# Unread products around the packed weights, smaller input pieces and other orders in a three-block sequence kernel

## The edit

TensorE makes ten products of a zeroed 128x128 tile before it waits for the packed weights, and eight after the packed weights' products; nothing reads them. The first sequence's input comes in three pieces (2, 2 and 4 tiles) where it came in two of 4. In the head, other orders stand on GpSimd (tables and low parts ahead of the weights' low parts), ScalarE (casts of the weights one step later) and VectorE (the second sequence's aggregates behind the first keys). A score tile waits for each of its operands just before the product that needs it, with the low part of q last. The tail is reordered on all five queues, and its PSUM banks are given out anew. The diff, cut to its core (the rest is of the kind of the last part, and the table of banks):

```diff
@@ constants and tables of banks @@
+PIECES = ((0, 2), (2, 4), (4, 8))
...
@@ SyncE: loads, then the tail @@
-            sp.dma_start(x_in[:, 0:GT, :], x0[:, 0:GT, :]).then_inc(s_x[0], 16)
-            sp.dma_start(x_in[:, GT:TB, :], x0[:, GT:TB, :]).then_inc(s_x[1], 16)
+            for n, (lo, hi) in enumerate(PIECES):
+                sp.dma_start(x_in[:, lo:hi, :], x0[:, lo:hi, :]).then_inc(s_x[n], 16)
             sp.dma_start(rope[:, 0:N // 2], d["rope"][:, 0:N // 2]).then_inc(s_rope[0], 16)
-            sp.dma_start(x_in[:, TB:T, :], d["x"][1].rearrange("(t p) d -> p t d", p=P)).then_inc(s_x[2], 16)
+            sp.dma_start(x_in[:, TB:T, :], d["x"][1].rearrange("(t p) d -> p t d", p=P)).then_inc(s_x[3], 16)
             sp.dma_start(rope[:, N // 2:N], d["rope"][:, N // 2:N]).then_inc(s_rope[1], 16)
             sp.dma_start(mid[:, :], d["mid"]).then_inc(s_mid, 16)
...
             stream("sp", step)
-            run_Dvb(29)
             run_Dh2(27)
             run_Dout(20)
+            run_Dvb(29)
             run_Dout(21)
+            run_Dout(22)
             run_Dvb(30)
+            run_Dout(23)
             run_Dh2(28)
+            run_Dvb(31)
+            run_Dout(24)
             run_Dh2(29)
-            run_Dout(22)
-            run_Dvb(31)
-            run_Dout(23)
-            run_Dout(24)
             run_Dout(25)
             run_Dout(26)
             run_Dout(27)
@@ GpSimd: set-up, before its tail @@
             gp.wait_ge(s_zero, 3)
-            first_rstd(0, slice(0, GT))
-            first_rstd(1, slice(GT, TB))
-            first_rstd(2, slice(TB, T))
+            for n, (lo, hi) in enumerate(PIECES):
+                first_rstd(n, slice(lo, hi))
             low(1, kTl[:, group(0)], kT32[:, 0, :], kTh[:, group(0)], s_kh, s_kl[0])
+            first_rstd(3, slice(TB, T))
             gp.wait_ge(s_mid, 16)
             gp.tensor_copy(ln_gb[:, :], ln_in).then_inc(s_gb, 1)
             gp.tensor_copy(b1[:].rearrange("p l a c -> p (l a c)"), b1_in).then_inc(s_b1, 1)
@@ -624,31 +625,30 @@
                                mask32[:, n, :].unsqueeze(1).to_broadcast([P, HP, 2 * W])).then_inc(s_mask, 1)
             gp.wait_ge(s_eye, 16)
             gp.tensor_copy(eye16[:, :], eye[:, :]).then_inc(s_mask, 1)
+            gp.wait_ge(s_xpos, 16)
+            table(0, 0)
+            table(1, 0)
+            gp.wait_ge(s_kl[1], 1)
+            low(2, ql[:, group(1)], qT32[:, 1, :], qh[:, group(1)], s_qh, s_ql[1])
+            low(3, kTl[:, group(2)], kT32[:, 0, :], kTh[:, group(2)], s_kh, s_kl[2])
             for l in range(DEPTH):
                 gp.wait_ge(s_wh, l + 1)
                 for n in range(3):
                     weights_low(l, n)
-                if l == 0:
-                    gp.wait_ge(s_kl[1], 1)
-                    low(2, ql[:, group(1)], qT32[:, 1, :], qh[:, group(1)], s_qh, s_ql[1])
+            low(4, kTl[:, group(3)], kT32[:, 1, :], kTh[:, group(3)], s_kh, s_kl[3])
             gp.wait_ge(s_wh, DEPTH + 1)
             up_low(0, 0)
             up_low(0, 1)
-            low(3, kTl[:, group(2)], kT32[:, 0, :], kTh[:, group(2)], s_kh, s_kl[2])
             up_low(1, 0)
             up_low(1, 1)
             gp.wait_ge(s_wl, 10)
             gp.memset(v_own[:, R - 1, :, 0:DH], 0.0)
             gp.memset(v_own[:, :, :, DH:DH + 1], 1.0).then_inc(s_ready, 1)
             gp.memset(kT[:, :, 0:W], 0.0).then_inc(s_ready, 1)
-            gp.wait_ge(s_xpos, 16)
-            table(0, 0)
-            low(4, kTl[:, group(3)], kT32[:, 1, :], kTh[:, group(3)], s_kh, s_kl[3])
-            table(1, 0)
             low(3, ql[:, group(2)], qT32[:, 0, :], qh[:, group(2)], s_qh, s_ql[2])
+            low(4, ql[:, group(3)], qT32[:, 1, :], qh[:, group(3)], s_qh, s_ql[3])
 
             second_rstd(0)
-            low(4, ql[:, group(3)], qT32[:, 1, :], qh[:, group(3)], s_qh, s_ql[3])
             run_xs(0)
             run_xs(1)
             table(0, 1)
...
@@ ScalarE @@
                     high(j - 3, qT32, qh, s_aq, s_qh)
-                if j in (2, 3):
-                    need(act, s_wqkv[j - 2], 16)
-                    act.activation(wqkv_h[:, j - 2], wqkv[:, j - 2], ACT.Copy).then_inc(s_wh, 1)
-                if j == 4:
+                if j in (3, 4):
+                    need(act, s_wqkv[j - 3], 16)
+                    act.activation(wqkv_h[:, j - 3], wqkv[:, j - 3], ACT.Copy).then_inc(s_wh, 1)
+                if j == 5:
                     act.wait_ge(s_w1, 16)
                     act.activation(w1_h[:], w1[:], ACT.Copy).then_inc(s_wh, 1)
...
@@ VectorE @@
 
+            for n, (lo, hi) in enumerate(PIECES):
+                dve.wait_ge(s_x[n], 16)
+                for t in range(lo, hi):
+                    statistics(t)
+                aggregates(lo, hi)
             for n in range(2):
-                dve.wait_ge(s_x[n], 16)
-                for t in range(n * GT, (n + 1) * GT):
-                    statistics(t)
-                aggregates(n * GT, (n + 1) * GT)
-            for n in range(2):
-                need(dve, s_newt0, n + 1)
+                need(dve, s_newt0, n + 2)
                 normalise(n)
-            dve.wait_ge(s_x[2], 16)
+            dve.wait_ge(s_x[3], 16)
             for t in range(TB, T):
                 statistics(t)
-            aggregates(TB, T)
             dve.wait_ge(s_waT, 2)
             dve.wait_ge(s_rope[0], 16)
             keys(0, 4)
+            aggregates(TB, T)
             dve.wait_ge(s_rope[1], 16)
             keys(1, 5)
             queries(0, 6)
@@ -1194,7 +1194,7 @@
             dve.wait_ge(s_qh, 1)
             dve.tensor_tensor(ql[:, group(0)], qT32[:, 0, :], qh[:, group(0)].bitcast(F32), ALU.subtract).then_inc(s_ql[0], 1)
             values_in(0, 7)
-            need(dve, s_newt0, 3)
+            need(dve, s_newt0, 4)
             normalise(2)
             dve.wait_ge(s_zero, 3)
...
@@ TensorE @@
 
+            def load(count):
+
+                for n in range(count):
+                    pe.matmul(ps[:, 7, 0:P], x2s[:, 0, :], x2s[:, 0, :], start=True, stop=True)
+
+            pe.wait_ge(s_zero, 3)
+            load(10)
             pe.wait_ge(s_pack, 16)
             for a in range(2):
                 pe.matmul(ps[:, 0, a * P:(a + 1) * P], wa[:, a, :], turn, start=True, stop=True)
@@ -1810,6 +1817,7 @@
                     last = pe.matmul(ps[:, bank, k * P:(k + 1) * P], xnT[:, n % 2, k * P:(k + 1) * P], waT[:, 2, :], start=True, stop=True)
                 last.then_inc(s_apv, 1)
 
+            load(8)
             transposes(0, 2)
             transposes(1, 3)
             pe.wait_ge(s_waT, 1)
@@ -1822,12 +1830,16 @@
 
             def run_S(g):
                 b = bank("S", g)
-                need(pe, s_ql[g // GT], 1)
+                tile = slice(g * P, (g + 1) * P)
+                need(pe, s_qh, g // GT + 1)
                 for n in range(2):
                     half = 2 * (g // TB) + n
+                    need(pe, s_kh, half + 1)
+                    pe.matmul(ps[:, b + n, :], qh[:, tile], kTh[:, group(half)], start=True, stop=False)
                     need(pe, s_kl[half], 1)
-                    last = split3(pe, ps[:, b + n, :], qh[:, g * P:(g + 1) * P], ql[:, g * P:(g + 1) * P],
-                                  kTh[:, group(half)], kTl[:, group(half)])
+                    pe.matmul(ps[:, b + n, :], qh[:, tile], kTl[:, group(half)], start=False, stop=False)
+                    need(pe, s_ql[g // GT], 1)
+                    last = pe.matmul(ps[:, b + n, :], ql[:, tile], kTh[:, group(half)], start=False, stop=True)
                 last.then_inc(s_asc, 1)
 
             def run_T(g):
...
@@ TensorE: the beginning of the reordered tail @@
             stream("pe", step)
             pe.wait_ge(a_oTc, 27)
             run_kT(28)
+            pe.wait_ge(a_ex1, 28)
+            run_wo(26)
             pe.wait_ge(d_qTc, 29)
-            run_wo(26)
-            pe.wait_ge(a_ex1, 28)
-            run_pT1(27)
-            pe.wait_ge(d_u1, 12)
             run_up2(22)
             pe.wait_ge(d_u0, 12)
-            run_hnT(24)
-            pe.wait_ge(a_sqq, 30)
             run_hT(30)
             pe.wait_ge(a_kTc, 29)
+            run_hnT(24)
+            pe.wait_ge(d_u1, 12)
+            run_pT1(27)
+            pe.wait_ge(a_sqq, 30)
+            run_hT(31)
+            pe.wait_ge(a_pTc0, 28)
             pe.wait_ge(d_x2, 27)
             run_sc(28)
+            pe.wait_ge(a_pTc1, 28)
+            run_pv0(27)
+            pe.wait_ge(d_hTl, 31)
+            run_pv1(27)
             pe.wait_ge(d_u2, 12)
-            run_pv0(27)
+            run_w2(21)
+            pe.wait_ge(a_vc, 30)
+            run_k(30)
+            pe.wait_ge(d_on0, 28)
+            run_qT(29)
             pe.wait_ge(d_hnTl, 25)
-            run_pv1(27)
-            pe.wait_ge(a_vc, 30)
-            run_qT(29)
-            pe.wait_ge(a_pTc1, 28)
-            run_k(30)
-            pe.wait_ge(a_pTc0, 28)
-            run_w2(21)
```

(358 more changed lines are left out.)

## The computation

```python
x = x + attn(layernorm(x))            # q, k, v = x @ W.T + b; q, k turned by a rope table;
                                      # softmax(q k^T / 8) v over all 1024 tokens, width 128
y = layernorm(x)
for l in range(2):                    # x = x + ffn(layernorm(x))
    h = shift_token(y)                # upper 64 channels come from the token before
    q, k, v = split(h @ wqkv[l])      # 8 heads of 64
    q, k = rotary_xpos(l2norm(q) * qs[l], l2norm(k) * ks[l])
    y = y + local_attention(q, k, v) @ wo[l]   # windows of 64, each sees itself and the one before
    h = layernorm(shift_token(y)) * ln_g[l] + ln_b[l]
    a, g = split(h @ w1[l] + b1[l])
    y = y + (a * gelu(g)) @ w2[l] + b2[l]
x = x + y
```

## The kernel as it stood

| | before |
|---|---|
| median of three runs | 409.75 us (408.76 to 410.04) |
| the profiled execution, its own time | 408.66 us |
| its span in the profile | 406.9 us |
| TensorE (PE) busy | 394.1 us, 97% |
| VectorE (DVE) busy | 341.3 us, 84% |
| ScalarE (ACT) busy | 327.4 us, 80% |
| GpSimd (POOL) busy | 302.1 us, 74% |
| share of TensorE in the chain that ended last | 90% |

### Profiler output for the unedited kernel

The page is one execution under the profiler, slowest core; times in us unless marked ns, Lnnn a source line. Parts: engine busy times, 40 slices in busy tenths (PEclk is TensorE's granted clock), DMA queues, the critical chain, the costliest instruction groups (busy, mean ns, idle before and its releaser), DMA issues.

```text
span 406.9 us, 12228 instructions
## 1 busy us (share of the span) xinstructions
PE 394.1 (97%) x4465; PEld 349.9 (86%) x4465; DVE 341.3 (84%) x893; ACT 327.4 (80%) x693; POOL 302.1 (74%) x335
## 2 busy tenths in 40 slices
PE   4989999999999999999999999999999999999996
PEld 3668989898889989898989898989999898989886
DVE  5965669998887878989898989898898989898775
ACT  2396457788678689988989998989899989899953
POOL 2548978796585669878787878788888888899221
PEclk9999999999999999999999999999999999999999
DMA  8800001012221101212121112311111122211201
GB/s 270 359 7 0 2 19 36 2 40 55 54 46 30 39 14 36 46 42 43 41 46 42 42 40 47 64 42 41 41 43 41 41 47 52 47 45 44 45 21 40
DMA packets 29987, 20.86 MB, mean 51 GB/s; under 512 B 20342, under 2 KB 24566, under 8 KB 29800
## 3 DMA queue, kind: packets, MB, share of 16 engines
q1 hardware_dynamic: 29640, 19.69, 19.2%
q10 hardware_dynamic: 288, 0.39, 0.4%
HBM read 6.43 MB, written 1.05 MB: 18 GB/s over the span
## 4 chain that ended last, share of the span: by engine, by line
PE 90%; DVE 4%; DMA 2%; ACT 1%; issue 1%; SPq 1%; ACTq 0%; DVEq 0%
PE ps L321 10%; PE ps L323 9%; PE ps L322 9%; PE ps L1902 8%; PE ps L1926 7%; PE ps L1891 7%; PE ps L1844 7%; PE ps L1976 6%; PE ps L1984 3%; PE ps L2004 3%; PE ps L2022 3%; PE ps L1943 3%; PE ps L1918 3%; PE ps L1837 3%; PE ps L1885 3%; PE ps L1804 2%
## 5 line engine op out<-in xcount | busy, mean ns | idle before, releaser
L804 ACT ACTIVATE arena<-ps,arena,yy 128x128 f32<-128x128 f32 x256 | 93.5, 468 | 13.8 <-DVE arena L1270 13.5
L339 POOL TENSOR_TENSOR yy<-mm,minus_half 128x17 f32<-128x17 f32 (+2 forms) x36 | 100.8, 2799 | 3.0
L1252 DVE TENSOR_TENSOR arena<-ps,xtab 128x512 f32<-128x512 f32 x64 | 43.9, 685 | 6.8 <-PE ps L323 6.1
L1265 DVE TENSOR_REDUCE arena<-ps 128x4 f32<-128x512 f32 x64 | 43.2, 677 | 4.4 <-PE ps L1891 4.1
L559 POOL TENSOR_TENSOR arena<-arena 128x512 f32<-128x512 f32 x32 | 41.0, 1281 | 6.9 <-DVE arena L1255 6.5
L1255 DVE TENSOR_TENSOR arena<-ps,xtab 128x512 f32<-128x512 f32 x64 | 43.6, 681 | 0.0
L564 POOL TENSOR_TENSOR arena<-arena 128x512 f32<-128x512 f32 x32 | 40.8, 1275 | 3.6 <-DVE arena L1255 3.5
L321 PE MATMUL ps<-wqkv_h,qh 128*128 128x512 f32 x96 | 42.9, 447 | 0.0
L1404 DVE TENSOR_REDUCE mm<-arena 128x16 f32<-128x1024 f32 x32 | 38.7, 1209 | 0.4 <-ACT arena L891 0.2
L1902 PEld LDWEIGHTS ps<-arena 128*64 128x64 f32 x1024 | 32.7, 137 | 6.6 <-issue 5.7
L323 PE MATMUL ps<-wqkv_h,ql 128*128 128x512 f32 x96 | 37.9, 395 | 0.0
(11 more groups left out here) (142 smaller groups left out, 1110.1 us busy)
## 6 DMA issues: line engine op xcount, KB each, us to landing
arena<-arena SPq DMA_DIRECT2D x64, 130.0 KB, 2.4
arena<-in_wqkv SPq DMA_DIRECT2D x2, 768.0 KB, 10.3
arena<-in_xpos SPq DMA_DIRECT2D x1, 1024.0 KB, 10.6
arena<-xs SPq DMA_DIRECT2D x32, 32.0 KB
out<-x_in SPq DMA_DIRECT2D x16, 64.0 KB, 2.3
arena<-xs SPq DMA_DIRECT2D x32, 31.8 KB
arena<-x2s SPq DMA_DIRECT2D x30, 32.0 KB
arena<-x2s SPq DMA_DIRECT2D x30, 31.8 KB
```

Of the source, the lines that this page charges most:

```text
L339: gp.tensor_tensor(y, x, minus_half[:, 0:x.shape[1]], ALU.pow).then_inc(done, 1)
L804: last = act.activation(pr[:, s % 2, b, c, :], ps[:, bank("sc", g)[b], c * P:(c + 1) * P], ACT.Exp, bias=nb[:, s, b * HP + c:b * HP + c + ...
L1252: dve.tensor_tensor(qk[:, r, a, :].rearrange("p (h c) -> p h c", h=H), ps[:, b, :].rearrange("p (h c) -> p h c", h=H), xtab[:, 2 * a, row: ...
L1265: return dve.tensor_reduce(out=mx[:, s, b * HP:(b + 1) * HP], in_=ps[:, bank("sc", g)[b], :].rearrange("p (c n) -> p c n", c=HP), axis=AX. ...
```

## Forecast, written ahead of the run

TensorE was taken to wait in the head, be full from 28 us, and the end to run over the copy of v: 409.75 - 2.2 (head) - 0.7 (tail), about 406.9 us, between 403.8 and 410.2 us.

## Measured

Change in run time: -0.23%.

The changed kernel takes 408.22 us, the kernel before 409.06 us (medians of 20 executions each). The ratio is 0.9977, 95% interval 0.9968 to 0.9986: a gain of 0.94 us by the ratio (the medians differ by 0.84 us), where 2.85 us had been forecast.

What follows compares the result with a forecast made beforehand.

Steps and rivals of the forecast that it cites:

- the sum for the head: Before 28 us: slow stretch 0.45, low part of q 0.45, smaller pieces 0.3 and later casts 1.0 together win 2.2 us.
- An earlier start is carried to the end: From 28 us TensorE is full with its work unchanged, so time won in the head should last to the end.
- The slow stretch on TensorE: Before 28 us: six products at slow pace cost up to 0.95 us; unread products should bring the later pace, 0.45 counted.
- The low part of q asked for last: At the first score product, 16.33 us: two products go ahead of the low part, winning some 0.45 us.
- The smaller pieces: In the head: smaller input pieces start VectorE perhaps 0.3 us sooner.
- The casts of the weights one step later: In the head: takes away most of TensorE's 1.22 us wait for a copy on ScalarE, counted as 1.0 us.
- The tail: At the end: issuing the copy of v earlier could win up to 2.5 us; 0.7 us counted.
- The copy of v: At the end: the chain runs over this queue copy, issued at 383.20 us; the new order puts it ahead of three transfers.
- The slower way that the prediction feared: At the end: later products wait for the delayed input copy and buffer conflicts, losing 4 us, giving 411.5 us; slower 0.14.

## Review

### Why the prediction was wrong

The main cause: the change also moved the two tables that GpSimd builds for the layers, four products of 4.98 us in all, to 17.80 us, beside VectorE's normalisations of the second sequence, and two of these took 1.32 and 1.20 us where four took 1.11 us in the kernel before. In the profiled executions that put the first score maximum 0.93 us and the second 1.79 us behind the kernel before, TensorE idled 2.07 us, and its granted clock fell (means of 0.84 and 0.73 over two stretches of 4 us). With one added wait that holds the tables back until the normalisations are done, the kernel takes 405.46 us instead of 408.22 (0.9916 of the kernel before, 0.9896 to 0.9936, instead of 0.9977, 0.9968 to 0.9986); with the tables moved alone in the kernel before it takes 410.67 us, 1.5 us more than that kernel by the ratio. The fall of the clock is the smaller part: the 8 of the changed kernel's 20 executions whose mean clock reads 1.000 have a median of 407.61 us, still 2.1 us above 405.46.

- The step that failed is the sum for the head, 0.45 + 0.45 + 0.3 + 1.0 = 2.2 us. It followed TensorE and has no term for the tables, whose move was in the diff: it put their new place beside VectorE's work at nothing, without a reason. That place cost some 2.5 us (0.9977 against 0.9916), and so the changed head as a whole gave nothing: the new tail alone gains 0.31% over the kernel before, the whole change 0.23%.
- With the tables held back, the head is worth 0.53% against the new tail alone (0.9916 against 0.9969), about 2.2 us, give or take 0.9 us by the two intervals. That this equals the forecast sum is in part luck, as the terms below show.
- "An earlier start is carried to the end" was right, for either sign: the delay of 1.09 us stands unchanged from the layer steps at 116 us to those at 354 us, and with the tables held back a lead of about 2.03 us does.
- The slow stretch on TensorE, put at 0.45 us on the path, came out larger, though 0.45 is not excluded. Without the unread products the changed kernel takes 408.87 us, and by the two ratios (0.9997 and 0.9977) they are worth 0.20% or about 0.8 us, give or take 0.6 us. With the head of the kernel before, its length changes from one execution to the next: the six products took 4.01 us in the profile that the prediction read, 4.81 us in that of the new tail alone and 3.59 us in that of the tables moved alone.
- The low part of q asked for last was put at 0.45 us, and was not tried alone. The first score product began 1.07 us earlier, by all parts together. At the first maximum little of that is left even with the tables held back: it begins 0.22 us ahead of the profile before (17.95 against 18.17 us), because VectorE has the value sums and four normalisations to do first. Against the profile of the new tail alone, whose head is that of before with a longer slow stretch, it is 1.30 us ahead (19.25 us).
- The smaller pieces, put at 0.3 us, gave nothing that the runs could show. The first piece came 0.41 us earlier (4.29 against 4.70 us), but VectorE waited 0.57 us for the third, and the first normalisation began at 7.83 us against 7.28. With the tables held back, the kernel takes 405.69 us with two pieces and 405.46 with three, four executions each.
- The casts of the weights one step later, put at 1.0 us, were not tried alone either. With the tables held back, the wait of 1.22 us for ScalarE's copy is gone, and there the lead grows by 1.34 us, from 0.22 us at the third maximum to 1.56 us at the fourth. But later casts make GpSimd's low parts of the weights later too, so that the tables could not go back to their old place: with the tables there, GpSimd made the first row of the layers 0.97 us later than before while TensorE came 1.72 us earlier, TensorE waited 2.67 us for it, and the kernel took 409.73 us.
- The tail was mis-sized, and in the forecast direction: 0.7 us were counted, and alone it gains 1.27 us. The copy of v, which the forecast was about, left the chain that ends last; what each of the tail's new orders gave was not tried apart. The slower way that the prediction feared, a tail that loses 4 us, did not come.

### What to carry to other kernels

Work that is moved into an engine's idle time still has a price when the other engine of the pair VectorE and GpSimd has short operations from SBUF to SBUF on the path, as VectorE's normalisations of 0.33 us were here: look for one that lasts as long as its neighbour on the other engine, and put a wait in front of the long one. A long diff of orders is read engine by engine, and each moved block is asked what runs beside it at its new time. When undoing a part makes things worse, find the next wait before giving the theory up: here the tables had two wrong places and a right one between them. Before two profiles are compared, see how far one kernel differs from itself: the same head came 1.17 us later in another execution.

### What the runs showed of the hardware

A VectorE operation of 0.33 us (a 128x128 normalisation from SBUF to SBUF) lasted 1.20 to 1.34 us beside a GpSimd tensor product of 1.27 to 1.29 us that had begun 0.04 to 0.16 us before it, and ended within 0.1 us of it, in all six cases: two in the changed kernel, two with the tables alone moved, two without the unread products. Beside GpSimd's casts of 0.6 us the same operation took 0.63 to 0.73 us, in the kernel before already. Operations of VectorE that read PSUM kept their times: in the changed kernel a maximum took 1.21 us, a value sum 0.68 us and a query product 0.74 us beside the table products, as they did in the kernel before with GpSimd idle. The Trainium skill, on the page "SBUF — State Buffer", section "Who interferes with whom", says that VectorE in its two-port mode and GpSimd share one pair of ports, and that whoever issues first holds it for a whole instruction while the other blocks. The trace agrees on the holding: 1.32 us where 0.33 is usual, with GpSimd first in all six cases. That the normalisations ran in that mode no run here shows.

TensorE's granted clock fell to half after an idle time of 2.07 us in the profiled execution of the changed kernel, and a pair of products took 1.92 us instead of 1.02. An idle time of that size did not always bring the fall: in the profile of the tables moved alone TensorE idled 2.29 us, and the same pair behind it took 1.02 us. Over the changed kernel's 20 executions, the 12 with a mean granted clock of 0.996 have a median of 408.42 us and the 8 with 1.000 one of 407.61 us; all executions of the new tail alone (10) and of the kernel with the tables held back (4) read 1.000, and there the profile has no idle time of TensorE above 1.3 us after the first 10 us. The granted clock on the page reads 1.00 in the head of the kernel before too, where the same products took 4.01 us for six. The trace's first record of the clock there is at 12.53 us (5.67 us in the changed kernel), so the 1.00 before it rests on no record, and the pace of the products is the better witness.
